# Routed experts of a decoder layer: slots of 128 rows spread among slots of 256 rows

### Which function is being tuned?

```python
def _L0_ffn_ref(x, sW1, sb1, sW2, sb2, rW1, rb1, rW2, rb2, gW, gb):
    ...
    def _expert_stack(x, W1, b1, W2, b2):
        h = jax.nn.gelu(jnp.einsum('btd,edf->ebtf', x, W1) + b1[:, None, None, :], approximate=False)
        return jnp.einsum('ebtf,efd->ebtd', h, W2) + b2[:, None, None, :]
    shared_enc = _expert_stack(x, sW1, sb1, sW2, sb2).sum(0)
    weights = jax.nn.softmax(x @ gW + gb, axis=-1)
    topv, topi = jax.lax.top_k(weights, TOP_K)
    gated = (jax.nn.one_hot(topi, E_ROUTER, dtype=weights.dtype) * topv[..., None]).sum(axis=-2)
    router_out = _expert_stack(x, rW1, rb1, rW2, rb2)
    router_enc = jnp.einsum('ebtd,bte->btd', router_out, gated)
    return shared_enc + router_enc + x
```

### What does the change do?

The 14 singles no longer stand behind all pairs. The order of slots is now six pairs and then seven rounds of eight slots, pair, pair, single, pair, pair, pair, single, pair, so the last slot is a pair. All engines' loops over the slots are rewritten for this order: one loop of three turns with two pairs each, and one of seven turns with eight slots each (on GpSimd the slots are written out, as before). Slots keep their rows in the DRAM buffer; the table that gives each slot its expert follows the new order. A single now begins its second product piece by piece as each Gelu is done, where a pair, and every slot before, waits for all four. The rows that are turned within a slot are those of the next slot's kind.

```diff
+ROUND = (1, 1, 0, 1, 1, 1, 0, 1)
+ROUNDS = SINGLES // ROUND.count(0)
+LEAD = PAIRS - ROUNDS * ROUND.count(1)
+
+def slot_kinds():
+    kinds, taken = (1,) * LEAD + ROUND * ROUNDS, [0, 0]
+    for whole in kinds:
+        yield whole, taken[whole]
+        taken[whole] += 1
+
+SLOTS = tuple(slot_kinds())
+
+def stores_of(par, t):
+    return sum(1 + SLOTS[k][0] for k in range(par, t, 2))
+
+def blocks_below(t):
+    return sum(1 + whole for whole, _ in SLOTS[:t])
...
-    c["firstblk"] = np.concatenate([2 * np.arange(PAIRS), 2 * PAIRS + np.arange(SINGLES + 2)]).astype(np.float32)[None]
+    c["firstblk"] = np.array([2 * k if whole else 2 * PAIRS + k for whole, k in SLOTS] + [0, 0], np.float32)[None]
+    c["eids"] = np.arange(NE, dtype=np.float32)[None]
...
         def _(sp):
...
-            with sp.Fori(0, PAIRS // 2 - 1) as i:
+            with sp.Fori(0, LEAD // 2) as i:
                 for par in range(2):
                     t = 2 * i + par
                     sp.wait_ge(xrt_full, t + 1)
...
+            with sp.Fori(0, ROUNDS) as i:
+                for q in range(len(ROUND)):
+                    par = q % 2
+                    t = i * len(ROUND) + (LEAD + q)
+                    whole, k = SLOTS[LEAD + q + 2]
+                    sp.wait_ge(xrt_full, t + 1)
+                    sp.wait_ge(meta_ready, t + 1)
+                    if whole:
+                        load_rows(i * ROUND.count(1) + k, par)
+                    else:
+                        load_single(i * ROUND.count(0) + k, par)
+                    sp.wait_ge(yr_full, t + 3)
+                    load_weights(t + 2, par)
...
         def _(pe):
...
-            def expert_tile(t, i, par, halves, emptied):
+            def expert_tile(t, i, par, halves, emptied, turned=2):
...
-                turn(1 - par, halves)
+                turn(1 - par, turned)
                 pe.wait_ge(yr_ready, emptied)
-                pe.wait_ge(hr_ready, t * 4 + 8)
+                if halves == 2:
+                    pe.wait_ge(hr_ready, t * 4 + 8)
                 for a in range(halves):
                     for f in range(4):
+                        if halves == 1:
+                            pe.wait_ge(hr_ready, t * 4 + (f + 5))
                         mm = pe.matmul(yp[:, par, a * DM:(a + 1) * DM], hT[:, par, f, a * P:(a + 1) * P],
                                        w2[:, par, f, :], start=(f == 0), stop=(f == 3))
...
-            with pe.Fori(0, PAIRS // 2) as i:
+            with pe.Fori(0, LEAD // 2) as i:
                 for par in range(2):
                     expert_tile(2 * i + par, i, par, 2, (2 * i + par) * 2 + 2)
-            with pe.Fori(0, SINGLES // 2) as i:
-                for par in range(2):
-                    expert_tile(2 * i + (par + PAIRS), i + PAIRS // 2, par, 1, 2 * i + (par + 2 * PAIRS + 3))
+            with pe.Fori(0, ROUNDS) as i:
+                for q in range(len(ROUND)):
+                    expert_tile(i * len(ROUND) + (LEAD + q), i * (len(ROUND) // 2) + (LEAD + q) // 2, q % 2,
+                                1 + ROUND[q], i * RBLK + (blocks_below(LEAD + q - 1) + 4),
+                                1 + ROUND[(q + 1) % len(ROUND)])
```

More of the change, by code:

```diff
@@ L1687 @@
 NROW = (NBLK + 2) * P
+ROUND = (1, 1, 0, 1, 1, 1, 0, 1)
+ROUNDS = SINGLES // ROUND.count(0)
+LEAD = PAIRS - ROUNDS * ROUND.count(1)
+assert ROUNDS * ROUND.count(0) == SINGLES and LEAD >= 2 and LEAD % 2 == 0 and len(ROUND) % 2 == 0 and ROUND[0] and ROUND[-1]
+def slot_kinds():
[8 more added lines that the diff above has]
+    return sum(1 + whole for whole, _ in SLOTS[:t])
+RBLK = sum(1 + whole for whole in ROUND)
 XP = 24
@@ L1714, in experts @@
         firstblk = sb("firstblk", [1, NRT + 2])
+        eids = sb("eids", [1, NE])
         padid = sb("padid", [P, ZR], I32)
@@ L1772, in experts @@
         w_loaded = sem("w_loaded")
-        NW = 9
+        NW = 10
         ident_in = sem("ident_in")
@@ L1828, in _ @@
                              (before[:], d["before"]), (allones[:], d["allones"]), (thr[:], d["thr"]),
-                             (firstblk[:], d["firstblk"]), (b2[:], d["b2"]), (padid[:], d["padid"]), (tokid[:], d["tokid"])):
+                             (firstblk[:], d["firstblk"]),
+                             (eids[:], d["eids"]), (b2[:], d["b2"]), (padid[:], d["padid"]), (tokid[:], d["tokid"])):
                 sp.dma_start(dst, src).then_inc(w_loaded, 16)
@@ L1870, in _ @@
                     load_weights(t + 2, par)
-            for par in range(2):
[L1872 to L1877, removed]
-                for par in range(2):
[L1879 to L1886, removed]
+            with sp.Fori(0, ROUNDS) as i:
[11 more added lines that the diff above has]
+                    load_weights(t + 2, par)
+            for par in range(2):
+                sp.wait_ge(yr_out[par], 16 * stores_of(par, NRT))
             for par in range(2):
@@ L1909, in _ @@
                 par = t % 2
-                single = t >= PAIRS
-                pool.wait_ge(yr_ready, 4 + (2 * PAIRS + t - PAIRS + 1 if single else 2 * t + 2))
+                pool.wait_ge(yr_ready, 4 + blocks_below(t + 1))
                 if t > 0:
-                    n = (t + 1) // 2
-                    pool.wait_ge(yr_out[1 - par], 32 * min(n, PAIRS // 2) + 16 * max(n - PAIRS // 2, 0))
-                for a in range(1 if single else 2):
+                    pool.wait_ge(yr_out[1 - par], 16 * stores_of(1 - par, t))
+                for a in range(1 + SLOTS[t][0]):
                     pool.indirect_dma_start(
@@ L2099, in turned, with expert_tile @@
                     .then_inc(xrt_ready, 1)
-            def expert_tile(t, par, halves):
+            def expert_tile(t, par, halves, following=2):
                 act.wait_ge(yr_full, t + 1)
@@ L2107, in expert_tile @@
                 act.wait_ge(xrt_full, t + 2)
-                turned(1 - par, halves)
+                turned(1 - par, following)
             act.wait_ge(xrt_full, 1)
             turned(0, 2)
-            with act.Fori(0, PAIRS // 2) as i:
+            with act.Fori(0, LEAD // 2) as i:
                 for par in range(2):
                     expert_tile(2 * i + par, par, 2)
-            with act.Fori(0, SINGLES // 2) as i:
-                for par in range(2):
-                    expert_tile(2 * i + (par + PAIRS), par, 1)
+            with act.Fori(0, ROUNDS) as i:
+                for q in range(len(ROUND)):
+                    expert_tile(i * len(ROUND) + (LEAD + q), q % 2, 1 + ROUND[q], 1 + ROUND[(q + 1) % len(ROUND)])
         @block.vector
@@ L2225, in _ @@
             link(V.tensor_scalar(limit[0:1], summed[0:1, 0], 2.0, None, ALU.mult))
-            V.scalar_tensor_tensor(weight[:], firstblk[:, 0:NE], 0.5, count[0:1, 1], ALU.mult, ALU.mult)
+            V.tensor_tensor(weight[:], eids[:], count[0:1, 1], ALU.mult)
             V.tensor_tensor(tcmp[:, 0], slots, each(limit[0:1], NRT + 2), ALU.is_ge)
@@ L2248, in _ @@
                 weighted(par, par, 0, 2)
-            with dve.Fori(0, PAIRS // 2 - 1) as i:
+            with dve.Fori(0, LEAD // 2 - 1) as i:
                 for par in range(2):
@@ L2252, in _ @@
                     weighted(2 * i + (par + 2), par, i + 1, 2)
[L2253 to L2256, removed]
+            with dve.Fori(0, ROUNDS) as i:
+                for q in range(len(ROUND)):
+                    par = q % 2
+                    per_round = stores_of(par, LEAD + len(ROUND)) - stores_of(par, LEAD)
+                    dve.wait_ge(yr_out[par], i * (16 * per_round) + 16 * stores_of(par, LEAD + q))
+                    weighted(i * len(ROUND) + (LEAD + q), par, i * (len(ROUND) // 2) + (LEAD + q) // 2, 1 + ROUND[q])
 def program(nc, d, out):
```

### Where does the old version spend its time?

One profiled execution on the slowest core, in us unless ns is written; L12 is line 12 of the kernel. 1 busy time (PEld: TensorE's weight loads), 2 busy tenths in 40 slices (PEclk: granted clock), 3 DMA queues, 4 the chain that ended last, 5 costly groups with the idle time before them and its releaser, 6 DMA issues. The chain is left out here.

```text
span 2933.6 us, 88712 instructions
## 1 busy us (share of the span) xinstructions
PE 2668.6 (91%) x37140; PEld 2054.2 (70%) x37140; DVE 2012.2 (69%) x6608; ACT 998.0 (34%) x2109; POOL 266.0 (9%) x213
## 2 busy tenths in 40 slices
PE   7955999999999999999999999789989999999996
PEld 3434787887887888887788788533335667888885
DVE  8647999999999999999999999655656200111111
ACT  4633333433333343333334333133324212333332
POOL 0000000000000000000000000000000660434342
PEclk9977999999999999999999999879998999999999
DMA  8873444354244425424442542300006322777777
GB/s 283 233 208 101 106 109 106 73 132 112 72 113 109 114 65 134 115 73 106 111 113 63 139 108 69 108 20 1 1 1 235 107 96 89 208 197 208 200 203 215
DMA packets 250899, 356.09 MB, mean 121 GB/s; under 512 B 71195, under 2 KB 173612, under 8 KB 241836
## 3 DMA queue, kind: packets, MB, share of 16 engines
q1 hardware_dynamic: 230092, 325.64, 39.7%
q0 software_dynamic: 20448, 25.29, 4.0%
HBM read 263.04 MB, written 89.60 MB: 120 GB/s over the span
## 5 line engine op out<-in xcount | busy, mean ns | idle before, releaser
L680 PE MATMUL ring<-valt,wbc 128*128 128x256 f32 x4096 | 937.4, 385 | 29.2 <-DMA valt<-valt_scratch 28.3
L680 PEld LDWEIGHTS ring<-valt,wbc 128*128 128x128 f32 x4096 | 771.0, 192 | 138.3 <-issue 30.7
L843 ACT COPY bc<-ring 128x512 f32<-128x512 f32 x256 | 150.0, 586 | 956.9 <-PE ring L680 956.9
L1005 DVE TENSOR_TENSOR uu<-phi,coef 128x64 f32<-128x64 f32 x1748 | 306.0, 214 | 4.9 <-issue 0.2
L2244 DVE TENSOR_SCALAR f_yr<-fp_y,f_meta 128x256 f32<-128x256 f32 x110 | 48.8, 480 | 378.3 <-PE fp_y L2031 378.3
L1011 DVE TENSOR_TENSOR phi<-phi,uu 128x64 f32<-128x64 f32 x1748 | 305.1, 214 | 0.1
L2022 PE MATMUL fp_h<-f_xrt,f_w 128*128 128x256 f32 (+1 forms) x992 | 202.5, 358 | 14.7 <-DMA f_b<-in_b_dram 13.9
L2031 PE MATMUL fp_y<-f_w,f_hT 128*128 128x256 f32 x880 | 207.4, 388 | 9.3 <-ACT f_hT L2105 3.1
L2105 ACT ACTIVATE f_hT<-fp_h,f_b 128x256 f32<-128x256 f32 (+1 forms) x248 | 111.4, 449 | 306.0 <-PE fp_h L2022 302.7
L1901 POOL COPY f_xn<-f_gk 128x32 f32<-128x32 f32 x3 | 0.7, 242 | 2290.0 <-DVE f_rowid L2222 2286.8
L1916 POOL DMA_INDIRECT out_dram<-f_yr,f_meta x110 | 170.8, 1553 | 340.3 <-DVE f_yr L2244 230.1
(11 more groups left out here) (249 smaller groups left out, 3881.0 us busy)
## 6 DMA issues: line engine op xcount, KB each, us to landing
f_w<-in_W_dram SPq DMA_DIRECT2D x128, 512.0 KB, 4.3
coef<-par_scratch SPq DMA_DIRECT2D x128, 256.0 KB, 6.2
fb<-fac_scratch SPq DMA_DIRECT2D x256, 128.0 KB, 3.0
fc<-fac_scratch SPq DMA_DIRECT2D x256, 128.0 KB
vtok_scratch<-p_vtok SPq DMA_DIRECT2D x32, 512.0 KB, 7.9
dub<-vtok_scratch SPq DMA_DIRECT2D x16, 1024.0 KB, 6.1
pinv<-par_scratch SPq DMA_DIRECT2D x64, 256.0 KB, 4.7
xg_scratch<-f_fill SPq DMA_DIRECT2D x16, 903.0 KB, 14.7
```

Of the source, the lines that this page charges most:

```text
L680: mm = pe.matmul(ring[:, p % 2, v * UT:(v + 1) * UT], wbc[:, k, g, first + v, :], valt[:, u % 2, k, :], start=(k == 0), stop=(k == 3))
L843: nc.scalar.copy(bc[:, gp, first:first + 2, i // 2, :], o).then_inc(bc_ready, 1)
L1005: made[k] = mark(V.tensor_tensor(uu[:, :, k].rearrange("p i (g b) -> p i g b", b=B), phi[:, t, ::-1, k, :].rearrange("p i (g b) -> p i g b ...
```

### How long did it take before?

| what | value |
|---|---|
| time before, median of 3 runs | 2938.17 us (2931.7 to 2944.97) |
| the profiled execution: its time / its span | 2935.39 us / 2933.6 us |
| mean granted TensorE clock of the profiled execution | 0.964 of full speed |
| TensorE matmul busy | 2668.6 us (91%) |
| ScalarE, VectorE, GpSimd busy | 998.0, 2012.2, 266.0 us |
| DMA over the span | 356.09 MB, mean 121 GB/s |
| routed slots, first product (L2022) | 992 matmuls, 202.5 us |
| routed slots, second product (L2031) | 880 matmuls, 207.4 us |
| Gelu of the routed slots (L2105) | 248, 111.4 us |
| scatter-add of the outputs (L1916) | 110, 170.8 us |

### Did it help?

The kernel now needs 1.3% more time.

The changed kernel takes 2976.05 us (median of 4 runs, 2972.31 to 2978.15) against 2938.17 us: 1.0127 times as long, 95% interval 1.0101 to 1.0153. It is slower by 37.9 us.

The account below looks back on a forecast made before the run. TensorE was taken to pace the pairs, and the weight load the singles. 93.2 - 73.0 - 7.7 + 4.85 = +17.4 us gave 2956 us, range 2945 to 2970; chances: slower 0.57, within half a per cent 0.36, faster 0.07.

Parts of the forecast that it names:

- a single among pairs costs 6.66 us, as the first single of the old order did: Singles between pairs: the next pair's weight load has only the single's short work to hide behind, 14 x 6.66 = 93.2 us.
- the pairs' slack gives nothing back, and the sum changes the pairs only by one interval of 7.74 us fewer: Pair stage: slack is behind TensorE, which sets the pace; one pair interval fewer before the tail, -7.7 us.
- back to back, singles alternate between 6.66 and 4.34 us, 5.61 us each: Singles of the old order, after all pairs: 13 intervals take 72.97 us, which the new order saves (-73.0 us).
- the tail grows by 4.85 us: Program end, now a pair: last scatter issued 11.45 us after the slot begins instead of 6.60, +4.85 us.
- Loop bodies of eight slots: Loops over the slots in the new order: may add something at each turn; no size given.
- The way to the other side: Load behind a pair lands in time, every single costs 4.34 us: sum -15 us, time 2923 us; faster given 0.07.

### Why the prediction had the direction and one cause right and the size wrong

**The main cause.** The changed kernel takes 2976.05 us against 2938.17, 1.0127 times as long (95% interval 1.0101 to 1.0153), because each single now stands between two pairs, where the load of the next pair's weights can't be hidden. The load for a slot starts when the slot two places ahead ends; with only a single between them (3.95 us of TensorE where nothing waits), TensorE waits 2.55 to 2.94 us each time, 38.1 us in 14 waits (13.9 us in 10 waits before). Behind seven of these waits the matmuls of the next pair ran slowly, which cost another 13 us. Singles back to back had cost 5.61 us on average; singles among pairs cost 6.84 us. Back to back, the wait ahead of a single lets the next load be asked for nearly when that single starts (from 0.20 us before to 0.10 us after it, in the last six), and not 0.98 to 1.35 us after it as among pairs.

**Step: a single among pairs costs 6.66 us, as the first single of the old order did.** Right in kind, a little low: 6.84 us, 2.5 us over the 14. The size goes with when the load is asked for: 0.91 us after the single's start at the one place in the kernel before where a single follows a pair, 0.98 us in the second single of each round of the new order (6.76 us on average), 1.11 to 1.35 us in the first (6.92 us). Why the first ones ask later is not shown. That the start of the load sets it was shown from two sides. With half of every pair's scatter left out the distance stayed at 6.95 us, so the scatter's traffic does not delay the load. With four weight buffers no slot waited for weights at all; and with both together all singles cost 3.95 us, and the whole kernel took 2919.86 us (2940.80 for the kernel before, measured beside it). With two singles side by side, a couple cost 12.65 us instead of 13.7, and the kernel 2952.21 us: the price goes by what stands between the slot that frees the buffer and the slot that needs it.

**Step: the pairs' slack gives nothing back, and the sum changes the pairs only by one interval of 7.74 us fewer.** This step failed, and it is the largest part of why the time lies above the forecast of 2956 us and above its range to 2970: the forecast priced the gaps as idle time alone, and put what follows them in the pair at nothing. Behind seven of the 13 gaps that have a pair interval after them, the next pair took 9.25 to 10.88 us, and all pairs together took 13.6 us more than at 7.74 each. In the first such stretch the granted clock was 1.00 up to the gap and 0.67 on average in the 5.2 us behind it, so part of the pair's first product ran at the lower of TensorE's two levels. That the idle time brings this on was shown by filling it: with ten matmuls on constants in each gap the load came no sooner, but all 13 pairs took 7.84 us or less, and the kernel took 2957.09 us, 1.0074 of before. The Trainium skill, page "TensorE: Matmul & The Clock Gate", section "HAM oscillation — how this bites in real kernels", describes a kernel in which TensorE's work between two waits for data is shorter than the wait: each wait drops the clock, and the next tile begins cold. The trace agrees that a wait for a load does it. It differs in two things: about 29 us of TensorE's work lay between the first two of these waits, which took 2.94 and 2.66 us, and six of the 13 pairs behind a gap ran without such a slow stretch.

**Step: back to back, singles alternate between 6.66 and 4.34 us, 5.61 us each.** The mean is measured; the alternation holds for the first four only, and the last six intervals take 5.25 to 5.52 us each. The trace of before also held the warning. One single there ran slowly behind a 2.04 us wait for its load, at a mean granted clock of 0.79 in the 2.60 us that hold its first product (2.50 us, where the other singles behind a wait took 2.05):

```profile
2875.77 2.50 PE L2022 MATMUL fp_h<-f_xrt,f_w 128*128 128x128 f32 x16 [2.04 <-DMA f_b<-in_b_dram]
```

It took 5.70 us up to the next start, without a wait there, instead of 4.34. The forecast took that single's cost into the average and did not carry it to 14 longer gaps.

**Step: the tail grows by 4.85 us.** It grew by 3.95 (13.41 to 17.36 us). That the program ends with a pair is a small price of its own.

**The rest.** The forecast's +17.4 us, +2.5 for the singles, +13.6 for the slow pairs, -0.9 for the tail and +5.7 ahead of the slots make the 38.2 us between the two profiled spans. The last of these is within what that part varies by: in eight profiles of these kernels the first slot starts anywhere from 2473.80 to 2484.68 us, and in two that hold the change's new table at 2473.80 and 2477.70 us, near the 2475.65 of before. Whether any of it is the change's doing stays open. Without the slow pairs alone the time would have been about 2962 us (an estimate: 2976.05 less 13.6), inside the range. Loop bodies of eight slots, which the forecast feared, cost the pairs nothing: pairs that wait for nothing keep their 7.74 us in them. Whether the later loads at the first single of each round are theirs is not shown. The new table and the piecewise second product cost nothing that shows: with these and the old order the slots took 446.90 us from first to last, against 444.54, and the kernel 2942.24 us in one run.

**The way to the other side** that the forecast named, singles at the cost of TensorE alone and 2923 us, was reached only by the kernel with four weight buffers that also leaves out half of each pair's scatter (2919.86 us), so not by the weights alone. With four buffers and the full scatter the kernel took 2991.88 us: the gate values of a slot are copied only after an earlier scatter-add has landed, the scatter-adds run one behind the other, the rows are loaded after that copy, and TensorE now waited for rows (57.2 us) and ran slowly behind those gaps. The Trainium skill, page "DMA: Bandwidth & Descriptors", section "Rules for kernel authors", advises issuing a DMA early and waiting for it late. The weights agree with it (no wait left), and the 57.2 us of waiting for rows show that every load of a slot has to be early.

### What carries over to other kernels?

Where two buffers alternate, price each slot by the slot that stands between the one that frees its buffer and itself; spreading short slots among long ones gives every one of them the worst neighbour, though loads and work stay the same. Look for that case in the trace before reordering (a boundary often holds it already), and price a gap on TensorE with the slow matmuls behind it, not as idle time alone. Giving one load an earlier start shows the next chain: follow what frees every buffer of the slot before expecting the sum.

### What did the runs show of the hardware that was not expected?

Gaps of 2.61 to 2.94 us on TensorE lowered the granted clock for part of the next pair in seven of 13 cases, which cost 1.5 to 3.1 us each, 13 us in all, beside the 17.4 us that the forecast gave the whole change. In the other six, gaps of 2.55 to 2.91 us did not, and in the kernel before one of 2.04 us did: the length of the gap alone does not tell which, and what does is not shown. With 2.4 us of matmuls on constants in each gap all 13 pairs ran at full speed.

With weights asked for earlier, scatter-adds ended later: with four buffers the median landing of a scatter-add, from 2600 to 2800 us of the span, was 5.9 us, against 5.5 in the changed kernel and 4.9 before. The two scatter-adds of a pair are issued 1.85 us apart (2655.56 and 2657.41 in the kernel with four buffers), and the next slot's wait for both to land, so an estimate of the chain's pace is 1.85 + 5.9 = 7.75 us for a pair, no less than the 7.74 us that TensorE takes for one; with the 4.9 us of before it is 6.75. That the earlier loads are what delays the scatter-adds fits this, but no run separates it from the waits that the chain itself made.
